# Exponents of the attention transposed as halves of 64 nodes, with other copies and another opening

## The diff under test

1. A unit's six 128x128 transposes become twelve, each of 64 nodes (64 rows of the exponents) by 128; the rows 0 to 63 go to one bank and the rows 64 to 127 to the other, in turn. One semaphore step follows all twelve, and both copies wait for it; ScalarE copies nodes 0 to 63 of all six heads, VectorE nodes 64 to 127.
2. The values of the second half of graphs (fills V0 to V3 there) are copied by VectorE instead of ScalarE, with a semaphore of their own. V3 is filled after unit 13 instead of 12.
3. VectorE's `finish` of a graph follows the copy of the even unit instead of the odd one.
4. The residual of the last graph's first part is added by GpSimd instead of VectorE.
5. In the opening TensorE's transposition of graph 2 and its score of graph 1 stand elsewhere, and VectorE does first_norm(1) and take_hT_low(0, 0) earlier and first_norm(2) later.

```diff
@@ -43,6 +43,7 @@
 ROW_TILES = P // HEAD
 ROWS = HEADS // ROW_TILES
 BLOCK = P // ROW_TILES
+SIDE = P // 2
 SETS = 2
 TILES = ROW_TILES // SETS
 UNITS = GRAPHS * SETS
@@ -66,7 +67,7 @@
 FILLS_BEFORE = [(n, f"{what}{g}") for g in range(GROUP) for n, what in ((0, "V"), (1, "T"))]
 FILLS_AHEAD = {2: [(1, "M2")]}
 FILLS_AFTER = {0: [(1, "M0")], 1: [(1, "M1")], 2: [(1, "M3")], 3: [(1, "M4")], 4: [(1, "M5")],
-               6: [(1, "V0")], 8: [(1, "V1")], 10: [(1, "V2")], 12: [(1, "V3")]}
+               6: [(1, "V0")], 8: [(1, "V1")], 10: [(1, "V2")], 13: [(1, "V3")]}
 RINGS = [FIRST_FILLS[bank::2] for bank in range(2)]
 RINGS += [[(0, "V1"), (0, "V3")], [(0, "V2")]]
 CONTEXT_BANKS = (2, 3)
...
@@ -293,7 +295,11 @@
                 return qk_ready, n * MIXES + g + 1
             if what[0] == "T":
                 return hT_ready, nth(FIRST_A + n, g)
-            return {"V": head_value_ready, "O": head_out_ready}[what[0]], nth(n, g)
+            return value_taken(n, g) if what[0] == "V" else (head_out_ready, nth(n, g))
+
+        def value_taken(n, g):
+
+            return (late_value_ready, g + 1) if n else (head_value_ready, g + 1)
 
         @block.sync
         def _(sp):
@@ -342,10 +348,9 @@
                 load_weights(layer)
             for n in range(HALVES):
                 for g in range(GROUP):
+                    sp.wait_ge(y_ready, nth(n, g))
                     if (n, g) == LAST_GRAPH:
-                        sp.wait_ge(last_y_ready, SETS)
-                    else:
-                        sp.wait_ge(y_ready, nth(n, g))
+                        sp.wait_ge(last_y_ready, 1)
                     sp.dma_start(graphs_of(out, graph(n, g), 1), features[:, graph(n, g):graph(n, g) + 1, :])\
                       .then_inc(out_stored, 16)
             sp.wait_ge(out_stored, 16 * GRAPHS)
@@ -375,8 +380,9 @@
                     for part in (0, 1):
                         pe.matmul(into, hT_of(0, c, 0)[part], w[0][:, c, :], start=(c == 0 and part == 0), stop=False)
                     if c == 0:
+                        high_score(0, 1)
+                    if c == 1:
                         transpose_h(0, 2)
-                        high_score(0, 1)
                 for c in range(CHUNKS):
                     pe.wait_ge(*((first_low_done[c], 1) if c < CHUNKS - 1 else (split_done, 1)))
                     last = pe.matmul(into, hT_of(0, c, 0)[0], w[1][:, c, :], start=False, stop=(c == CHUNKS - 1))
@@ -625,20 +631,22 @@
                                          qkT[rows, n, 1, c, g, :], start=True, stop=True)
                 last.then_inc(heads_in_psum, 1)
 
-            def transpose_prob(v, i):
+            def transpose_probs(v):
                 n, g, tiles = unit(v)
-                bank, c = i // ROWS, i % ROWS
-                if c == 0 and v:
-
-                    pe.wait_ge(pT_ready_dve if bank else pT_ready_act, v)
-                elif c == 0:
-                    pe.wait_ge(head_value_ready, nth(0, GROUP - 1 - bank))
-                if c == 0:
-                    pe.wait_ge(head_exp_done, v * TILES + bank + 1)
-                last = pe.transpose(probsT_bank[bank][:, c * NODES:(c + 1) * NODES],
-                                    scores[:, g % 2, c * ROW_TILES + tiles[bank], :], ident[:, :])
-                if c == ROWS - 1:
-                    last.then_inc(pT_in_psum, 1)
+                if v:
+                    pe.wait_ge(pT_ready_act, v)
+                    pe.wait_ge(pT_ready_dve, v)
+                else:
+                    pe.wait_ge(head_value_ready, nth(0, GROUP - 1))
+                for part in range(TILES):
+                    pe.wait_ge(head_exp_done, v * TILES + part + 1)
+                    for c in range(ROWS):
+                        at = (part * ROWS + c) * SIDE
+                        for b in range(P // SIDE):
+                            nodes = slice(b * SIDE, (b + 1) * SIDE)
+                            last = pe.transpose(probsT_bank[b][:, at:at + SIDE], scores[nodes, g % 2, c * ROW_TILES + tiles[part], :],
+                                                ident[nodes, nodes])
+                last.then_inc(pT_in_psum, 1)
 
             def output(into, n, g, k):
                 for b in range(ROW_TILES):
@@ -650,7 +658,7 @@
             def outputs(graph_nth):
 
                 n, g = graph_nth // GROUP, graph_nth % GROUP
-                pe.wait_ge(head_value_ready, nth(n, g))
+                pe.wait_ge(*value_taken(n, g))
                 ring_free(n, f"O{g}")
                 pe.wait_ge(pT_ready_act, (graph_nth + 1) * SETS)
                 pe.wait_ge(pT_ready_dve, (graph_nth + 1) * SETS)
@@ -662,10 +670,11 @@
 
                 n, g = LAST_GRAPH
                 if s == 0:
-                    pe.wait_ge(head_value_ready, nth(n, g))
+                    pe.wait_ge(*value_taken(n, g))
                     pe.wait_ge(heads_ready, GRAPHS * ROW_TILES)
-                for part, copied in enumerate((pT_ready_act, pT_ready_dve)):
-                    pe.wait_ge(copied, (GRAPHS - 1) * SETS + s + 1)
+                pe.wait_ge(pT_ready_act, (GRAPHS - 1) * SETS + s + 1)
+                pe.wait_ge(pT_ready_dve, (GRAPHS - 1) * SETS + s + 1)
+                for part in range(TILES):
                     for c in range(ROWS):
                         last = output(last_bank[s], n, g, c * ROW_TILES + s * TILES + part)
                 last.then_inc(last_in_psum, 1)
@@ -676,8 +685,7 @@
                         head_scores(v // SETS + 1)
                     for item in FILLS_AHEAD.get(v, ()):
                         fill(*item)
-                    for i in range(ROWS * TILES):
-                        transpose_prob(v, i)
+                    transpose_probs(v)
                     if v >= SETS and v % SETS == 0:
                         outputs(v // SETS - 1)
                     for item in FILLS_AFTER.get(v, ()):
@@ -842,9 +850,9 @@
 
             def take_probsT(v):
                 n, g, tiles = unit(v)
-                act.wait_ge(pT_in_psum, v * TILES + 1)
-                act.activation(probsT[:, g % 2, tiles[0], :, :],
-                               probsT_bank[0][:, 0:ROWS * NODES].rearrange("p (k n) -> p k n", k=ROWS), ACT.Copy)\
+                act.wait_ge(pT_in_psum, v + 1)
+                act.activation(probsT[:, g % 2, tiles[0]:tiles[-1] + 1, :, 0:SIDE],
+                               probsT_bank[0][:, 0:TILES * ROWS * SIDE].rearrange("p (j k n) -> p j k n", j=TILES, k=ROWS), ACT.Copy)\
                    .then_inc(pT_ready_act, 1)
 
             def head_exponent(v, parts=range(TILES)):
@@ -870,8 +878,9 @@
                     take_probsT(v)
                     if v + SETS < UNITS:
                         head_exponent(v + SETS)
-                    for item in FILLS_AFTER.get(v, ()):
-                        take(*item)
+                    for n, what in FILLS_AFTER.get(v, ()):
+                        if what[0] != "V":
+                            take(n, what)
 
             def take_first_high(c):
                 at = first_chunk(c)
@@ -1269,9 +1278,14 @@
 
             def take_probsT(v):
                 n, g, tiles = unit(v)
-                dve.wait_ge(pT_in_psum, v * TILES + TILES)
-                dve.tensor_copy(probsT[:, g % 2, tiles[-1], :, :],
-                                probsT_bank[1][:, 0:ROWS * NODES].rearrange("p (k n) -> p k n", k=ROWS)).then_inc(pT_ready_dve, 1)
+                dve.wait_ge(pT_in_psum, v + 1)
+                dve.tensor_copy(probsT[:, g % 2, tiles[0]:tiles[-1] + 1, :, SIDE:NODES],
+                                probsT_bank[1][:, 0:TILES * ROWS * SIDE].rearrange("p (j k n) -> p j k n", j=TILES, k=ROWS)).then_inc(pT_ready_dve, 1)
+
+            def take_late_value(n, g):
+                dve.wait_ge(head_value_in_psum, nth(n, g))
+                dve.tensor_copy(head_value[:, n, g, :, 0:HEAD],
+                                ring_of(n, f"V{g}")[:, 0:FEATS].rearrange("p (k n) -> p k n", k=HEADS)).then_inc(late_value_ready, 1)
 
             def finish(n, g):
 
@@ -1298,9 +1312,10 @@
                     dve.wait_ge(inv_sum_done, nth(n, g) + part)
                     dve.tensor_tensor(normed, wide[:, :, :, 0:HEAD], sums.unsqueeze(3).to_broadcast([P, ROWS, TILES, HEAD]), ALU.mult)\
                        .then_inc(head_out_ready, 1)
-                    dve.wait_ge(bias_added, nth(n, g))
-                    dve.wait_ge(head_out_ready, nth(n, g) + part)
-                    dve.tensor_tensor(at, normed, at, ALU.add).then_inc(last_y_ready, 1)
+                    if part:
+                        dve.wait_ge(bias_added, nth(n, g))
+                        dve.wait_ge(head_out_ready, nth(n, g) + part)
+                        dve.tensor_tensor(at, normed, at, ALU.add).then_inc(last_y_ready, 1)
 
             def attention():
                 residual(FIRST_A - 1, 0)
@@ -1318,10 +1333,13 @@
                 for v in range(UNITS):
                     if v % SETS == 0 and v + SETS < UNITS:
```

(27 more changed lines are left out.)

## What the kernel has to compute

```python
def _L3_gnn_ref(input_graph, adj, Wq, bq, Wk, bk, Wv, bv, beta):
    q = _split_heads(input_graph @ Wq + bq)
    k = _split_heads(input_graph @ Wk + bk)
    v = _split_heads(input_graph @ Wv + bv)
    scores = jnp.einsum('bhqd,bhkd->bhqk', q, k) / jnp.sqrt(jnp.asarray(HD, input_graph.dtype))
    adj_e = adj[:, None, :, :]
    scores = scores + beta * adj_e
    scores = jnp.where(adj_e > 0, scores, jnp.asarray(-9000000000000000.0, scores.dtype))
    probs = jax.nn.softmax(scores, axis=-1)
    out = jnp.einsum('bhqk,bhkd->bhqd', probs, v)
...
h = jnp.maximum(_layernorm(x, axis=-1), 0.0)
x = x + _L3_gnn_ref(h, adj, ...)
```

## Where the time went without the edit

| | us |
|---|---|
| median of 2 runs (364.45 to 365.86) | 365.16 |
| profiled execution, its time | 364.27 |
| its span on the slowest core (cores: 360.6 to 362.6) | 362.6 |
| TensorE matmul busy (97%) | 352.9 |
| TensorE weight load busy (86%) | 311.2 |
| VectorE busy (82%) | 295.9 |
| ScalarE busy (45%) | 163.4 |
| GpSimd busy (33%) | 119.5 |
| TensorE's share of the chain that ended last | 96% |

### Its profile

How to read it: one execution, slowest core, us unless ns; L and a number is a source line. 1 busy time by engine, 2 the same in 40 slices (tenths; PEclk the granted TensorE clock), 3 DMA queues, 4 the chain that set the end, 5 groups by cost and what they waited for, 6 DMA issues and landing times.

```text
span 362.6 us, 7663 instructions; the slowest of 8 cores (360.6 to 362.6 us)
## 1 busy us (share of the span) xinstructions
PE 352.9 (97%) x2816; PEld 311.2 (86%) x2816; DVE 295.9 (82%) x975; ACT 163.4 (45%) x365; POOL 119.5 (33%) x202
## 2 busy tenths in 40 slices
PE   6999999999999999999999999999999999999994
PEld 5998898898898898899789789789789789878883
DVE  4889899899978868899868699799699996547775
ACT  2533344244252243235356531425522737967882
POOL 3100870683480672690591000000000228111122
PEclk9999999999999999999999999999999999999999
DMA  7999840100201300210020003200000000001111
GB/s 169 286 245 317 152 126 11 56 0 2 66 2 26 106 1 12 76 45 2 2 62 5 0 1 121 77 2 0 2 0 0 3 0 2 1 2 35 38 48 67
DMA packets 9620, 19.62 MB, mean 54 GB/s; under 512 B 1648, under 2 KB 6640, under 8 KB 9456
## 3 DMA queue, kind: packets, MB, share of 16 engines
q1 hardware_dynamic: 9584, 19.14, 19.2%
HBM read 17.57 MB, written 1.57 MB: 53 GB/s over the span
## 4 chain that ended last, share of the span: by engine, by line
PE 96%; DVE 1%; DMA 1%; ACT 1%; issue 0%; POOL 0%; DVEq 0%
PE bank L119 23%; PE bank L121 22%; PE bank L120 22%; PE bank L361 5%; PE bank L436 4%; PE bank L437 4%; PE bank L557 3%; PE bank L638 3%; PE bank L405 2%; PE bank L646 2%; PE bank L624 2%; DMA features<-in_x 1%; PE bank L427 1%; PE bank L420 1%; PE bank L548 0%
## 5 line engine op out<-in xcount | busy, mean ns | idle before, releaser
L119 PE MATMUL bank<-weights_high,hT 128*128 128x384 f32 x285 | 99.9, 351 | 0.0
L121 PE MATMUL bank<-weights_high,hT 128*128 128x384 f32 x285 | 95.9, 336 | 0.1
L120 PE MATMUL bank<-weights_low,hT 128*128 128x384 f32 x285 | 95.5, 335 | 0.0
L119 PEld LDWEIGHTS bank<-weights_high,hT 128*128 128x128 f32 x285 | 53.6, 188 | 1.0
L120 PEld LDWEIGHTS bank<-weights_low,hT 128*128 128x128 f32 x285 | 53.7, 188 | 0.9
L121 PEld LDWEIGHTS bank<-weights_high,hT 128*128 128x128 f32 x285 | 53.5, 188 | 0.0
L964 DVE TENSOR_TENSOR proj<-bank,directed_bias 128x384 f32<-128x384 f32 x72 | 38.8, 551 | 9.9 <-PE bank L121 9.6
L119 PE MATMUL bank<-hT,weights_high 128*128 128x512 f32 x108 | 44.2, 409 | 0.1
L121 PE MATMUL bank<-hT,weights_low 128*128 128x512 f32 x108 | 42.1, 390 | 0.0
L120 PE MATMUL bank<-hT,weights_high 128*128 128x512 f32 x108 | 42.1, 389 | 0.0
L739 ACT ACTIVATE h<-h,shift,rstd 128x384 f32<-128x384 f32 x24 | 17.0, 707 | 47.0 <-POOL shift L1383 46.9
(11 more groups left out here) (130 smaller groups left out, 721.0 us busy)
## 6 DMA issues: line engine op xcount, KB each, us to landing
raw_weights<-in_weights SPq DMA_DIRECT2D x17, 576.0 KB, 5.5
out<-features SPq DMA_DIRECT2D x8, 192.0 KB, 2.0
directed_bias<-in_directed_bias SPq DMA_DIRECT2D x1, 1152.0 KB, 16.8
features<-in_x SPq DMA_DIRECT2D x4, 192.0 KB, 3.6
features<-in_x SPq DMA_DIRECT2D x1, 768.0 KB, 12.0
raw_weights<-in_weights SPq DMA_DIRECT2D x3, 192.0 KB, 6.0
directed_bias<-in_directed_bias SPq DMA_DIRECT2D x3, 192.0 KB, 9.9
directed_gamma<-in_directed_gamma SPq DMA_DIRECT2D x1, 576.0 KB, 10.2
```

The lines of the kernel that those rows point to most:

```text
L119: pe.matmul(out, left[0], right[0], start=start, stop=False)
L120: pe.matmul(out, left[0], right[1], start=False, stop=False)
L121: return pe.matmul(out, left[1], right[0], start=False, stop=stop)
```

## On the chip

About level: a run takes 0.43% less time than it did.

The changed kernel takes 363.71 us (median) against 365.26 us for the kernel before, measured beside it: a ratio of 0.9957, with a 95% interval of 0.9946 to 0.9969. It is faster by about 1.6 us, 0.4%. The forecast was 3.8 us. All ratios compare only executions in which no die ran slow; two of the changed kernel's, at 408 us, are left out.

A forecast was written before the change was run, and what follows sets the result against it. TensorE was taken to bound the attention stage. Transposes -3.5, ScalarE's wait -0.3, tail -0.5 and VectorE +0.5 summed to -3.8 us, giving 361.4 us, between 357.9 and 366.0 us.

The forecast's parts named there:

- the one that gave 0.5 us back for new waits: VectorE takes the V copy, about 0.5 us more per V graph, and now and then holds TensorE up: 0.5 us back.
- What the half transposes save: Attention's 16 units: twelve halves at 0.037 us, two at a time, take 0.44 instead of 0.66 us; 3.5 us off TensorE's chain.
- the strongest counter-case: Halves do not overlap, 0.092 us each; a unit takes 1.10 us, the kernel 372.2 us; no separate chance given.
- the tail: Kernel's end: the first part's addition leaves VectorE, freeing 0.75 us; 0.5 us counted, as last products start at 358.46.
- ScalarE's wait: By the later V3 fill, TensorE's wait of 0.31 us for ScalarE goes; counted as 0.3 us.
- The opening: The opening's new order is worth about nothing, since TensorE waits there for VectorE's h for 0.9 us in all.

## Afterwards

### Why the prediction was wrong

The direction was right, the size was not: 3.8 us were forecast, 1.6 us came. The step that failed is the one that gave 0.5 us back for new waits: against the same kernel with whole transposes 2.2 us came back.

- **What the half transposes save.** The prediction took 0.22 us from each of 16 units, 3.5 us in all, by pricing a half at the 0.037 us of a score product. A half costs 0.52 / 12 = 0.043 us, so a unit takes 0.52 us instead of 0.66 us. Six units stood behind score products and had cost 0.81 us, which the prediction didn't see. Together the saving is 3.1 us. The halves do overlap; the strongest counter-case (0.092 us each, 372.2 us) did not occur. The Trainium skill, "TensorEngine Tiling (Array Packing)", section "Key Properties", says that different tiles can load and multiply in parallel; by that rule, the trace agrees, with 0.043 us a half against 0.11 us for a whole one.
- **What comes back.** The prediction gave back 0.5 us for VectorE and nothing else. What did come back is the main cause of the small result: with whole transposes and all else of the change kept, TensorE's gaps in the attention sum to 1.8 us in the median core, with the halves to 4.0 us, so 2.2 of the 3.1 us saved were lost in waits. The kernel with whole transposes was only 0.4 us slower (ratios 0.9969, 0.9959 to 0.9979, and 0.9957, 0.9946 to 0.9969). Two things fill the gaps, and a third comes behind one of them:
  - *Instruction blocks, absent from the prediction.* TensorE's instructions arrive in blocks of 256. The change adds 192 (96 transposes, each a load and a matmul) to the attention and runs through them in less time. On one core of the changed kernel TensorE waited 1.47 and 1.37 us at entries to a block; the kernel before waited 0.34 and 1.05 us, so 1.45 us came back there. That is the largest case with core 4's: over the eight cores such waits were 1.5 to 2.8 us, before 1.1 to 1.6 us, and on four cores they did not grow. What shows that these are block waits: with 64 or 128 idle instructions placed in earlier layers the waits moved to other work but stayed at the same place in the block of 256, and the kernel took 2.7 us more (of which, with 128, 0.9 us lie behind the last recorded instruction). The prediction had seen the wait of 0.99 us before and taken it for part of the tail, a fixed thing.
  - *VectorE, mis-sized.* In the last graphs, between whose units the value products stand, TensorE on core 0 waited 0.41, 0.61, 0.18 and 0.16 us, 1.4 us in all, for VectorE's bank, against 0.5 us given back. The prediction added up VectorE's work per graph and didn't look at its order: division, value copy and exponent copy stand in a row, and only the last one releases TensorE. With the division alone moved behind the exponent copy, the waits of 0.41 and 0.61 us vanished on all eight cores, which shows their cause; the wait of 0.18 us became 0.71 us. The time was 362.3 us, ratio 0.9938 [0.9916, 0.9960] against 0.9957 [0.9946, 0.9969], so the gain in time is not clear of the noise.
  - *The granted clock, absent from the prediction.* Behind a block wait of 1.47 to 1.48 us the clock fell to half for 3.4 us on three of the eight cores, and the work up to the next output products took 2.9 to 3.5 us, where it took 2.0 us at full clock. By then the next block had landed, so these cores had no second wait: from the end of the first wait to the last product they took 6.3 to 6.4 us, as long as the two cores with a full clock and a second wait of 1.35 to 1.37 us. One core, with waits of 1.20 and 0.28 us and a full clock, took 5.2 us. In the timed executions 96 of 240 cores had the low mean clock (0.995 or less), against 6 of 440 in the kernel before and 1 of 72 with whole transposes. What this alone adds to the kernel's time was not measured apart.
- **ScalarE's wait.** The 0.31 us ahead of unit 14 went, as forecast, and 0.23 us behind it too. But in the graphs before, between whose units the query and key products stand, TensorE, now faster, waited twice for ScalarE's copies, 0.26 us each, where it had waited 0.12 us each, and 0.20 us for VectorE. So this term is near nothing in sum. Leaving ScalarE the value copies showed no cost: 362.36 us with them there, ratio 0.9946 [0.9917, 0.9975].
- **The tail.** 0.5 us were forecast. From the last output product to the end the median core took 3.59 us before and 3.43 us after: 0.16 us. VectorE's addition of 0.75 us ran for the most part beside TensorE's last wait and products, so only its end counted. On core 4 before, the slowest, it began at 358.43 us, and the last division began 0.64 us after TensorE had gone on; on core 7, where the addition had begun well ahead of that moment, 0.35 us after. So about 0.3 us were to be had on core 4, and nothing on core 7.
- **The opening.** Forecast: nothing. The new opening alone in the kernel before measured 0.4 us (ratio 0.9989, 0.9980 to 0.9998). The prediction looked only at the one wait of 0.9 us; which part of the opening gives the 0.4 us stays open.

On core 0 the terms add up: -3.1 (transposes) - 0.5 (ScalarE, near unit 14) + 1.4 (VectorE) + 1.45 (blocks) + 0.5 (waits between the query and key products, 0.72 us against 0.24 us) - 0.2 (tail) is -0.45 us. From its first score products to the end this core went from 60.0 to 59.4 us, by 0.6 us. In the median core the attention took 59.9 us before and 59.4 us after, and its start moved from 302.0 to 301.55 us. Core 3, with block waits of only 1.48 us in all and a full clock, had the shortest attention: 59.7 us before, 58.0 us after. So about half a microsecond of the 1.6 us is the attention's in these profiles and 0.4 us the opening's by its own run; the rest is not accounted for, and single executions scatter by that much.

### What to carry to other kernels

Where an engine that sets the time runs through many short instructions, its instruction supply is a resource like any other: count the instructions per block of 256, look for "issue" waits at equal remainders, and price a split into more instructions with it. Before work is moved to an engine with idle time, follow its program order to the one instruction that releases the bottleneck; what stands in front of that one costs. The same work behind it costs less, though here part of the gain came back one unit later. Look at all cores before one of them is taken as the case: here the longest block waits stood on two of eight, and on three others a fallen clock had taken the place of the second wait. A gain on the bottleneck should be set against the next limits behind it, since here 2.2 of 3.1 us met them.

### What the runs showed of the hardware

- TensorE's instructions arrive in blocks of 256, and TensorE waits where a block is late. On core 0 of the changed kernel the blocks entered at 345.44, 350.61 and 355.47 us stand 5.2 and 4.9 us apart. On its eight cores the packet of a late block began 1.5 to 2.9 us after the entry to the block before, took 0.9 to 1.8 us, and TensorE went on 1.25 to 1.53 us after its landing (13 waits). What sets the first of these delays stays open. The output's stores alone do not: with 64 instructions more, on core 0, a packet began 3.4 us after the entry, and the store ahead of it had ended 3.5 us earlier. Moving the boundaries by 64 idle instructions cost 2.7 us, the clock that fell with it included.
- On three of the eight cores of the changed kernel the granted clock fell from 1.00 to 0.50, the lower level of 1.2 GHz, for 3.4 us behind a block wait of 1.47 to 1.48 us. A product of 384 columns followed the one before it by 0.32 us there, by 0.17 us at full clock.
- Transposes of 128 rows behind products of 32 rows took 0.81 us, behind full-size products 0.66 us. Halves of 64 rows took 0.52 us in both places. The Trainium skill, "TensorEngine Tiling (Array Packing)", section "Key Properties", says that a change of tiling mode drains the engine; by that rule, the trace agrees, with 0.15 us for whole ones behind the products of 32 rows. The halves change the mode in both places, so no run here shows what they pay.
- In the profiled execution of the changed kernel cores 4 and 7 lost 3.9 and 3.5 us to core 0 in the opening. On core 7 TensorE waited 1.50 and 0.99 us for VectorE, and its clock stayed at 1.00. On core 4 TensorE waited 1.97 us for VectorE, which waited 1.8 us for the adjacency's transfer. Then the granted clock fell (stretches on core 4, with busy us of each engine, granted clock, DMA share and GB/s):

```profile
18.00:26.00 8.00, 7.90 (x47) 7.58 (x46) 5.69 (x20) 3.59 (x12) 0.70 (x1) 1.00 0.97 260
26.00:28.00 2.00, 0.13 (x1) 0.13 (x1) 0.49 (x5) 1.08 (x2) 0.00 (x0) 1.00 0.96 200
28.00:30.00 2.00, 2.00 (x8) 1.87 (x9) 1.94 (x11) 0.04 (x1) 0.00 (x0) 0.52 0.98 200
30.00:32.00 2.00, 2.00 (x10) 1.96 (x10) 1.75 (x5) 1.12 (x1) 0.70 (x1) 0.62 1.04 317
32.00:34.00 2.00, 2.00 (x15) 2.00 (x14) 1.37 (x3) 0.87 (x2) 0.00 (x0) 1.00 0.93 292
```

  After 2 us with hardly a matmul it stood at 0.52 and 0.62, near the lower level of 1.2 GHz, and then again at 1.00, 2.4 GHz. The wait and the clock thus cost nearly 4 us together. This execution took 366.44 us where the median is 363.71 us. It is the only one of the 30 behind the ratio in which a core was more than 2.2 us over the median core; with the old opening put back it was one of 10, in the kernel before one of 55. That is too few to say whether the new opening matters for it.
